# Causal attention with experts: the last query tile's mask moves from mask products to the instruction that takes its row maxima

## The diff under test

For query tile 3, TensorE leaves the four mask products out. VectorE takes that tile head by head: one instruction adds the mask from SBUF to the scores in PSUM, negates them, writes them to `p` in SBUF and takes the row minimum. ScalarE's exponentials of that tile read these masked, negated scores from `p` with scale -1 and overwrite them. The banks of piece 2 are released by the maxima, not by the exponentials. The mask tile has a buffer of its own, 128x512; the buffer `col` now shares memory with `res`.

```diff
+    DVE_MASKED = (2,)
...
+        mask = sb("mask", [P, T], F32)
...
+        col = res[:, :, :].rearrange("p t d -> p (t d)")
...
+        def raw_at(n, k):
+            counts = [2 * len(PIECE[i]) if i in DVE_MASKED else len(PIECE[i]) for i in range(3)]
+            return n * sum(counts) + sum(counts[:k + 1])
...
-                pool.memset(col[:, 0:P], 0.0).then_inc(const_step, 1)
+                pool.memset(mask[:, :], 0.0).then_inc(const_step, 1)
...
-                            nc.scalar.activation(p[:, n % 2, h, Q_AT[q]:Q_AT[q] + w],
-                                                 ps_s[:, (3 * n + k) % 2, h, S_AT[q]:S_AT[q] + w], ACT.Exp,
-                                                 bias=top[:, n % 2, q, h:h + 1]).then_inc(exp_done, 1)
+                            dst = p[:, n % 2, h, Q_AT[q]:Q_AT[q] + w]
+                            src, scale = ps_s[:, (3 * n + k) % 2, h, S_AT[q]:S_AT[q] + w], 1.0
+                            if k in DVE_MASKED:
+                                src, scale = dst, -1.0
+                            nc.scalar.activation(dst, src, ACT.Exp, bias=top[:, n % 2, q, h:h + 1],
+                                                 scale=scale).then_inc(exp_done, 1)
...
+                    if n >= 2 and k in DVE_MASKED:
+                        dve.wait_ge(lo_23, 2 * n - 2)
                     for q in PIECE[k]:
                         w = (q + 1) * P
-                        nc.vector.tensor_reduce(top_raw[:, n % 2, q, :, 0],
-                                                ps_s[:, (3 * n + k) % 2, :, S_AT[q]:S_AT[q] + w], AX.X, ALU.max,
-                                                negate=True).then_inc(max_raw, 1)
+                        src = ps_s[:, (3 * n + k) % 2, :, S_AT[q]:S_AT[q] + w]
+                        if k in DVE_MASKED:
+                            for h in range(2):
+                                nc.vector.tensor_tensor_reduce(
+                                    p[:, n % 2, h, Q_AT[q]:Q_AT[q] + w], src[:, h, :], mask[:, T - w:], -1.0, 3e38,
+                                    ALU.add, ALU.min, top_raw[:, n % 2, q, h, 0:1]).then_inc(max_raw, 1)
+                        else:
+                            nc.vector.tensor_reduce(top_raw[:, n % 2, q, :, 0], src, AX.X, ALU.max,
+                                                    negate=True).then_inc(max_raw, 1)
...
-                    if g >= 2:
-                        pe.wait_ge(exp_done, {0: 8 * n - 2, 1: 8 * n, 2: 8 * n + 4}[k])
+
+                    n2, k2 = (g - 2) // 3, (g - 2) % 3
+                    if g >= 2 and k2 in DVE_MASKED:
+                        pe.wait_ge(max_raw, raw_at(n2, k2))
+                    elif g >= 2:
+                        pe.wait_ge(exp_done, 8 * n2 + (4, 6, 8)[k2])
...
-                                                 stop=False, skip_group_check=k == 0)
-                    for q in PIECE[k]:
+                                                 stop=i == 2 and k in DVE_MASKED, skip_group_check=k == 0)
+                    for q in PIECE[k] if k not in DVE_MASKED else ():
```

More of the change, by code:

```diff
@@ L238, in post_ln_layer @@
         yt_lo = sb("yt_lo", [P, T], F32R)
-        col = sb("col", [P, T], F32)
+        mask = sb("mask", [P, T], F32)
         w_first = sb("w_first", [P, 3, BANK], F32)
         res = sb("res", [P, QT, D], F32)
+        col = res[:, :, :].rearrange("p t d -> p (t d)")
         x1 = sb("x1", [P, B, QT, D], F32)
@@ L465, in _ @@
                 pool.wait_ge(const_step, 6)
-                pool.affine_select(out=col[:, 0:P], in_=col[:, 0:P], compare_op=ALU.is_ge, fill=MASKED, base=0,
+                pool.affine_select(out=mask[:, T - P:], in_=mask[:, T - P:], compare_op=ALU.is_ge, fill=MASKED, base=0,
                                    pattern=[[-1, P]], channel_multiplier=1).then_inc(const_step, 1)
@@ L470, in _ @@
                     pool.tensor_copy(half_b[r, 0, DQ:2 * DQ], ident[r, r]).then_inc(const_step, 1)
-                    pool.tensor_copy(half_b[r, 1, DQ:2 * DQ], col[r, r]).then_inc(const_step, 1)
+                    pool.tensor_copy(half_b[r, 1, DQ:2 * DQ], mask[r, T - P + r.start:T - P + r.stop]).then_inc(const_step, 1)
                     pool.wait_ge(const_step, 9 + 2 * half)
@@ L731, in take_col @@
                     if b > 0:
-                        act.wait_ge(m_filled, filled_at(("z", b - 1)))
-                    nc.scalar.activation(col[:, :], ps_z[:, :], ACT.Copy).then_inc(col_done, 1)
+                        act.wait_ge(x_norm, QT * b)
+                    nc.scalar.activation(col, ps_z[:, :], ACT.Copy).then_inc(col_done, 1)
                 def gate_part(b):
@@ L884, in maxima @@
                         dve.wait_ge(exp_done, 8 * n - 8)
+                    if n >= 2 and k in DVE_MASKED:
+                        dve.wait_ge(lo_23, 2 * n - 2)
                     for q in PIECE[k]:
                         w = (q + 1) * P
-                        nc.vector.tensor_reduce(top_raw[:, n % 2, q, :, 0],
-                                                ps_s[:, (3 * n + k) % 2, :, S_AT[q]:S_AT[q] + w], AX.X, ALU.max,
-                                                negate=True).then_inc(max_raw, 1)
+                        src = ps_s[:, (3 * n + k) % 2, :, S_AT[q]:S_AT[q] + w]
[7 more added lines that the diff above has]
+                                                    negate=True).then_inc(max_raw, 1)
                     tiles = slice(PIECE[k][0], PIECE[k][-1] + 1)
-                    dve.wait_ge(max_raw, 4 * n + PIECE[k][-1] + 1)
+                    dve.wait_ge(max_raw, raw_at(n, k))
                     nc.vector.tensor_reduce(top[:, n % 2, tiles, :], top_raw[:, n % 2, tiles, :, :], AX.X,
@@ L1163, in scores @@
                             for h in range(2):
-                                nc.tensor.matmul(banks[h][:, S_AT[q]:S_AT[q] + w], qt[rows[h], n % 2, a, q * P:w],
+                                ins = nc.tensor.matmul(banks[h][:, S_AT[q]:S_AT[q] + w], qt[rows[h], n % 2, a, q * P:w],
                                                  kt[rows[h], n % 2, c, 0:w], start=i == 0 and q == PIECE[k][0],
-                                                 stop=False, skip_group_check=k == 0)
-                    for q in PIECE[k]:
+                                                 stop=i == 2 and k in DVE_MASKED, skip_group_check=k == 0)
+                    for q in PIECE[k] if k not in DVE_MASKED else ():
                         end = S_AT[q] + (q + 1) * P
@@ L1222, in turn_out @@
                         pe.wait_ge(col_done, b + 1)
-                        src = col[:, :]
+                        src = col
                     else:
```

## The program it belongs to

```python
att = jnp.einsum('bhcq,bhCq->bhcC', q, k) / d_query
T = x.shape[1]
causal = jnp.arange(T)[:, None] >= jnp.arange(T)[None, :]
att = jnp.where(causal, att, -jnp.inf)
p = jax.nn.softmax(att, axis=-1)
y = jnp.einsum('bhcC,bhCv->bhcv', p, v)
z = jnp.einsum('dvh,bhcv->bcd', W, y) * (math.sqrt(d_embed / d_value) / num_heads)
...
x = _layernorm(x + _L0_attn_ref(...), axis=-1)
x = _layernorm(x + _L0_ffn_ref(...), axis=-1)
```

## The kernel as it stood

| | before |
|---|---|
| time, median of 3 | 404.61 us |
| the profiled execution: time, span | 404.62 us, 402.8 us |
| granted TensorE clock, mean | 0.994 |
| TensorE busy | 389.5 us, 97% |
| VectorE busy | 327.0 us, 81% |
| ScalarE busy | 288.4 us, 72% |
| GpSimd busy | 305.9 us, 76% |
| chain that ended last, by engine | PE 83%, ACT 6%, DVE 3%, issue 3% |

### Profiler output for the unedited kernel

One profiled execution on the slowest core, in us unless ns is written; L12 is line 12 of the kernel. 1 busy time (PEld: TensorE's weight loads), 2 busy tenths in 40 slices (PEclk: granted clock), 3 DMA queues, 4 the chain that ended last, 5 costly groups with the idle time before them and its releaser, 6 DMA issues.

```text
span 402.8 us, 11549 instructions
## 1 busy us (share of the span) xinstructions
PE 389.5 (97%) x4318; PEld 301.2 (75%) x4318; DVE 327.0 (81%) x751; ACT 288.4 (72%) x557; POOL 305.9 (76%) x298
## 2 busy tenths in 40 slices
PE   7899999999999999999999999999899999999992
PEld 6666777777777777777777777777688888888882
DVE  2798898888789898788989788988839768788774
ACT  2598888888888788897888889898854444444440
POOL 2278768877776879997689998889896528778684
PEclk9999999999999999999999999999999999999997
DMA  8829977899988999998798886898997222333430
GB/s 183 236 40 173 182 134 132 156 166 144 175 149 132 149 165 159 151 170 133 134 173 163 166 156 133 154 183 174 194 186 188 80 81 82 87 118 86 118 93 26
DMA packets 178710, 57.43 MB, mean 143 GB/s; under 512 B 167040, under 2 KB 174208, under 8 KB 178464
## 3 DMA queue, kind: packets, MB, share of 16 engines
q1 hardware_dynamic: 178512, 56.12, 73.2%
q10 hardware_dynamic: 144, 0.59, 0.6%
HBM read 13.64 MB, written 1.11 MB: 37 GB/s over the span
## 4 chain that ended last, share of the span: by engine, by line
PE 83%; ACT 6%; DVE 3%; issue 3%; POOL 2%; DMA 2%; SPq 0%; DVEq 0%; POOLq 0%; ACTq 0%
PE ps_m L362 21%; PE ps_s L1164 17%; PE ps_s L362 15%; PE ps_z L362 5%; PE ps_y L1194 5%; PE ps_y L1196 4%; PE ps_y L1195 4%; PE ps_m L1204 4%; ACT p L687 3%; PE ps_s L1172 3%; DMA k_raw<-in_L_attn_K_dram 2%; DVE top_raw L887 2%; ACT ph L702 1%; ACT v L676 1%; POOL ph L509 0%
## 5 line engine op out<-in xcount | busy, mean ns | idle before, releaser
L509 POOL TENSOR_TENSOR ph<-p,ph 128x896 f16<-128x896 f32 x64 | 121.5, 1898 | 21.8 <-ACT ph L702 16.6
L687 ACT ACTIVATE p<-ps_s,top 128x128 f32<-128x128 f32 (+3 forms) x256 | 117.3, 531 | 13.9 <-DVE top L892 13.7
L887 DVE TENSOR_REDUCE top_raw<-ps_s 128x2 f32<-128x256 f32 (+3 forms) x128 | 102.1, 818 | 27.3 <-PE ps_s L1172 27.1
L1164 PE MATMUL ps_s<-kt,qt 64*128 64x128 f32 (+3 forms) x768 | 86.8, 345 | 0.7 <-ACT p L687 0.7
L790 ACT ACTIVATE qt<-ps_s 128x512 fp32r<-128x512 f32 x64 | 38.3, 598 | 52.1 <-PE ps_s L362 52.0
L1164 PEld LDWEIGHTS ps_s<-kt,qt 64*128 64x128 f32 x768 | 54.7, 185 | 27.3 <-issue 11.7
L1194 PEld LDWEIGHTS ps_y<-v,p_t 128*128 128x128 f16 x640 | 57.3, 97 | 10.3 <-issue 7.4
L1194 PE MATMUL ps_y<-v,p_t 128*128 128x66 f16 x640 | 64.7, 195 | 0.0
L1195 PE MATMUL ps_y<-v,p_t 128*128 128x64 f16 x640 | 64.1, 192 | 0.0
L1196 PE MATMUL ps_y<-v,p_t 128*128 128x66 f16 x640 | 64.0, 193 | 0.0
L1020 DVE SCALAR_TENSOR_TENSOR kt<-ps_s,qt 128x512 fp32r<-128x512 f32 x64 | 43.9, 686 | 17.9 <-ACT qt L790 16.3
(11 more groups left out here) (181 smaller groups left out, 759.5 us busy)
## 6 DMA issues: line engine op xcount, KB each, us to landing
c_row<-c_rows SPq DMA_DIRECT2D x32, 256.0 KB, 3.3
x<-in_L_attn_x_dram SPq DMA_DIRECT2D x4, 256.0 KB, 6.1
p_t<-ph SPq DMA_TRANSPOSE x64, 5.5
w_first<-in_L_ffn_W_dram SPq DMA_DIRECT2D x6, 128.0 KB, 4.2
out_dram<-x SPq DMA_DIRECT2D x3, 256.0 KB, 2.5
q_raw<-in_L_attn_Q_dram ACTq DMA_DIRECT2D x1, 512.0 KB, 5.6
k_raw<-in_L_attn_K_dram SPq DMA_DIRECT2D x1, 512.0 KB, 7.5
v_raw<-in_L_attn_V_dram SPq DMA_DIRECT2D x1, 512.0 KB, 5.1
```

What stands on the lines that cost most here:

```text
L509: pool.tensor_tensor(ph[:, n % 2, h, 1, cols], p[:, n % 2, h, cols], ph[:, n % 2, h, 0, cols], ALU.subtract).then_inc(lo_23, 1)
L687: nc.scalar.activation(p[:, n % 2, h, Q_AT[q]:Q_AT[q] + w], ps_s[:, (3 * n + k) % 2, h, S_AT[q]:S_AT[q] + w], ACT.Exp, bias=top[:, n % 2, ...
L887: nc.vector.tensor_reduce(top_raw[:, n % 2, q, :, 0], ps_s[:, (3 * n + k) % 2, :, S_AT[q]:S_AT[q] + w], AX.X, ALU.max, negate=True).then_i ...
L1164: nc.tensor.matmul(banks[h][:, S_AT[q]:S_AT[q] + w], qt[rows[h], n % 2, a, q * P:w], kt[rows[h], n % 2, c, 0:w], start=i == 0 and q == PIE ...
```

## A guess before measuring

TensorE, busy for 97% of the span, was taken to set the pace. Keeping about 0.12 of 0.19 us in each of 29 steady pairs, 3.5 us in all, gave 401.1 us, range 398.3 to 405.6.

## Measured

The edit hardly moved the run time (-0.31%).

The kernel with the change takes 403.11 us (median of five runs, 402.75 to 404.58) beside 404.62 us for the kernel before in the same session: a ratio of 0.9969, 95% interval 0.9957 to 0.9982. That is 1.5 us less.

A forecast was written before the change was run, and what follows sets the result against it.

The forecast's parts named there:

- Removed products: On TensorE, four mask products per pair hold about 0.19 us, 6.1 us over 32 pairs; the 0.28 us gap ahead stays.
- 0.12 us kept in each of 29 steady pairs: On TensorE, about 0.12 of the 0.19 us saved stays in each steady pair, 3.5 us in all.
- VectorE's new work: On VectorE, two additions with a reduction replace one reduction of 1.22 us: 1.36 to 1.68, taken as 1.5, 0.28 more.
- The slack of 0.25 us in front of the scores: Ahead of TensorE's next scores, the low half of the next kt may come roughly 0.25 us later without harm.
- The exponentials that read SBUF, the earlier release of the scores' banks and the longer clearing of the mask: Side effects of the change, claimed to move nothing that ends last; no time was given to them.
- The dear new instruction: On VectorE, 0.95 us each makes kt 0.5 us later, 0.2 beyond slack, so 410 us; chance of slower overall 0.23.

## Afterwards

### Why the prediction was right in its direction and wrong in its size

The forecast was 401.1 us, 3.5 us less; measured were 403.11 us, 1.5 us less. The main cause of the gain is that TensorE is spared the four mask products per pair: with the products dropped and VectorE left as it was, a steady slot (one in which VectorE has no extra work) took 8.35 us instead of 8.45, the same as with the change, and the kernel took 402.5 us beside 405.0.

The gain is small for these reasons, told by the profiled executions, in which the change wins 1.05 us between VectorE's rows for the next k (`kt`) of the first pair and of the last. A steady slot gains 0.10 us and not 0.12; over 29 pairs that would be some 2.8 us and not 3.5. Slots that VectorE sets gain nothing from dropping the products, so that this alone wins 2.4 us. The longer work on VectorE, with ScalarE's exponentials that read SBUF, gives 0.9 of it back, which was measured by itself with the products kept. And in the profiled execution two waits for a transposing DMA cost 0.6 us more. This sum, from one execution of each kernel, gives 0.9 us where 1.05 were measured.

- Removed products, 0.19 us per pair, with the gap in front of them unchanged. This step failed. From the scores' last weight load to the values' first it was 0.47 us and is 0.37, so 0.10 us is won. Of the 0.19 us, 0.12 were the products' loads and 0.07 the gap behind them, and what stands between the scores and the next loads grew from 0.28 us in front of the products to 0.36 in front of the values. The Trainium skill's page "TensorEngine Tiling (Array Packing)", section "Key Properties", says that changing the tiling mode drains TensorE. The trace fits: the scores and the mask products are both of 64 rows, the values of 128, and the change of mode, which used to follow short products of 64 and 128 columns with 0.07 us of gap, now follows scores of 512 columns. Behind products of 512 columns the steady slots show 0.26 to 0.28 us of gap where the number of rows stays (scores to mask products, next q to values) and 0.36 to 0.37 where it changes, in either direction (next k to scores, and now scores to values). That the change of mode is what makes the 0.08 us was not tried by itself.
- 0.12 us kept in each of 29 steady pairs. This step failed as well. That 0.12 is near to the 0.10 measured is luck: the forecast took too much for the products and then took 0.07 off for a VectorE row that, in a steady slot, holds nobody up. By its own terms (the low half of the next k 0.10 us later, TensorE 0.19 sooner, 0.25 of slack) only 0.04 would have come off. The count was wrong too. Each slot is marked by the start of VectorE's row for the low half of the next k; of the 31 distances between such rows 23 got shorter, by 2.0 us in all. In the four slots in which VectorE has other work on top, such as a residual sum, a layer norm or a bound (pairs 14, 22, 28 and 31), it is VectorE that TensorE waits for, and there its longer work counts: with it the distances grew by 0.14 to 0.16 us each, whether the products were dropped or kept. I read one steady slot and took it for all; that some slots have norms and bounds on VectorE could have been read from the kernel's order.
- VectorE's new work, 1.5 us instead of 1.22. The estimate was too dear: the reduction and its step to the small one took 1.26 us, the new pair 1.34. The Trainium skill's page "VectorE: DVE Perf Modes", section "Two Vector instructions with no wait between them", says that an instruction that writes out its accumulator is two, and the trace agrees: a row of 0.69 us and one of 0.08, which lies under the next row's start.
- The slack of 0.25 us in front of the scores. It held for the 0.08 us that VectorE's work grew by: with the products kept and VectorE's part alone the steady slot kept its length (8.46 against 8.45 us), and the gap in front of the scores stayed 0.36.
- The exponentials that read SBUF, the earlier release of the scores' banks and the longer clearing of the mask move nothing that ends last. Not quite: in the change's profile two products with the values waited for their transposed probabilities, 0.6 us in all. With DMAs that turn half as much and land 2.2 us sooner these waits are gone, but the lead over a kernel before with the same DMAs is 1.8 us, so this is the smaller part. The earlier release and the clearing were not tried by themselves.
- The dear new instruction (0.95 us each) that would have made the kernel slower did not come: it takes 0.69.

The distances that grew in the change's trace, 1.0 us in all, are thus 0.6 in the slots that VectorE sets, 0.3 in the two slots that wait for the DMA, which also miss their own gain, and 0.06 at the beginning.

### What to carry to other kernels

An instruction's share of the order is not what is won by removing it: look at which gap comes to stand in front of the instruction behind it, and measure from the last load that stays to the next that stays. And when work moves from the engine that sets the pace to one that is 81% busy, look for the slots in which the second engine sets the pace already; there the move costs its full price, while the saving is nothing.

### What the runs showed of the hardware that was not expected

The times of one session scatter by up to 2.7 us (the kernel before 404.26 to 406.98). One profile shows a reason: an execution of the kernel before, with transposing DMAs that turn half as much, that took 406.21 us. Its stretches at the start (length, TensorE busy and products, granted clock, DMA share, GB/s):

```profile
8.00:12.00 4.00, 3.36 (x16) 0.71 0.93 213
12.00:16.00 4.00, 4.00 (x39) 0.86 1.18 297
```

In the 3 us ahead of them TensorE had been busy for 2.93 us at a granted clock of 1.00. Then, for part of these stretches, the granted clock was the lower of its two levels, 1.2 GHz; in the other five profiles both stretches show 1.00. In two of them TensorE had been about as busy in the 3 us ahead, 2.91 and 3.00 us, so these profiles don't show what made the clock fall. Its first kt row (VectorE's row for the low half of k) starts at 13.70 us, in the others at 11.89 to 12.04. From the first to the last kt row it needs 268.59 us, like the kernel before with 268.66. So distances between rows tell kernels apart here that the total times tell apart only over many runs.
